# Attention stages of a two-layer kernel: divisions, first maxima and their rows rearranged

### Which function is being tuned?

```python
def layer0(x, gn_weight, gn_bias, qkv_weight, qkv_bias, proj_weight, proj_bias):
    xn = group_norm(x, gn_weight, gn_bias)              # x: (2, 256, 64, 64) float32, 32 groups
    qkv = einsum('oc,bchw->bohw', qkv_weight, xn) + qkv_bias
    q, k, v = split(qkv, 3), each as (b, 4 heads, 64, 4096)
    attn = softmax(einsum('bhdk,bhdq->bhkq', q, k) / sqrt(64), axis=-1)
    out = einsum('bhkq,bhdq->bhdk', attn, v)
    return x + einsum('oc,bchw->bohw', proj_weight, out) + proj_bias

def layer1(x, gamma0, beta0, w0, gamma1, beta1, w1):
    out = conv3x3(relu(batch_norm(x, gamma0, beta0)), mean(abs(w0)) * sign(w0))
    out = conv3x3(relu(batch_norm(out, gamma1, beta1)), mean(abs(w1)) * sign(w1))
    return out + x
```

### What was edited?

A first pair's column sums and division move from the second pair's projection stage into that pair's first query block, where every other block has them. In the stage, all 32 units of the first block come first, and three units of the second block behind them (before, four, among the others); in the query blocks the units run three ahead, and the negation falls into group 14 between that group's two units, where it stood in group 13. m_neg and the identity become fp16. The stage's rows are made in step 7 in the bank of an earlier v block, before the last v projection and no longer after it. In a first block's group 0 the products of both tiles precede the subtraction of the maxima. VectorE's split of the next pair's weights and input moves from groups 0 to 3 of a last block to groups 8 to 14, the input in halves.

```diff
@@ -68,14 +68,14 @@
 GROUPS_A = KT // 2
 
 
-LEAD = 2
+LEAD = 3
 ROWS_AT = GROUPS_A - 1
-NEGATE_AT = GROUPS_A - 1 - LEAD
+NEGATE_AT = GROUPS_A - 2
 
 
 def units_of(qb, group):
 
-    at = [(qb + 1) * UNITS + 2 * (group + LEAD) + i for i in range(2)]
+    at = [(qb + 1) * UNITS + 2 * group + LEAD + i for i in range(2)]
     return [(a // UNITS, a % UNITS) for a in at if a < NB * UNITS]
 
 
@@ -84,14 +84,12 @@
     return [(0, t * NB + kb) for t in range(QT)]
 
 
-def ahead(n):
-
-    return [(1, kb) for kb in n]
-
-
-STAGE_UNITS = (first_units(0) + first_units(1) + first_units(2) + ahead((0, 1)) + first_units(3) + first_units(4) +
-               ahead((2, 3)) + first_units(5) + first_units(6) + first_units(7))
-VISITS = [(2, 1, 2, 2)] + [(0, 1, 2, 2)] * 5 + [(0, 0, 0, 2), (0, 0, 0, 2)]
+AHEAD = [(1, u) for u in range(LEAD)]
+FIRST_UNITS = [unit for kb in range(NB) for unit in first_units(kb)]
+STAGE_UNITS = FIRST_UNITS + AHEAD
+VISITS = ([(2, 2, 1, 2, 2)] + [(0, 0, 1, 2, 2)] * 3 + [(0, 0, 0, 2, 2)] * 2 +
+          [(0, 0, 0, 0, 2), (0, 0, 0, 0, 1)])
+STAGE_ROWS = 2
 
 
 def visit_units(step, visit):
@@ -131,11 +129,17 @@
 NP = len(DIVIDE_AT)
 PS = TB // NP
 SUMS_AT = 2
+SPLIT_AT = 8
 
 
 def halves(it):
 
     return LAST_HALVES if it % NB == NB - 1 else DVE_HALVES
+
+
+def sums_left(it):
+
+    return it % (2 * NB) != 0
 
 
 def halves_until(it, kt):
@@ -443,7 +447,8 @@
         o_all = sb("o_all", [P, CB, N])
         m_part = sb("m_part", [P, 2, 2, UNITS])
         m_max = sb("m_max", [P, 2 * QT])
-        m_neg = sb("m_neg", [P, 2 * QT])
+        m_neg = sb("m_neg", [P, 2 * QT], F16)
+        ident16 = sb("ident16", [P, P], F16)
         max_pair = [g.ps_max, g.ps[:, 6:8, :]]
         acc_dve = g.ps_misc
 
@@ -467,6 +472,7 @@
         mx_ready, mx_used = sem("mx_ready"), sem("mx_used")
         m_max_done = sem("m_max_done")
         m_neg_ready = sem("m_neg_ready")
+        ident_ready = sem("ident_ready")
         m_rows_ready = sem("m_rows_ready")
         m_rows_done = sem("m_rows_done")
         out_ready = sem("out_ready")
@@ -550,9 +556,9 @@
             def split_x(it0, n):
 
                 pool.wait_ge(x_hi_ready, it0 + n + 1)
-                pool.wait_ge(x_lo_ready, it0 + n)
+                pool.wait_ge(x_lo_ready, (it0 + n) * CB)
                 nc.gpsimd.tensor_tensor(x_lo[:, n % HS], xn[:, n % XS], x_hi[:, n % HS],
-                                        ALU.subtract).then_inc(x_lo_ready, 1)
+                                        ALU.subtract).then_inc(x_lo_ready, CB)
 
             def sums(it):
 
@@ -702,6 +708,7 @@
                 nc.scalar.activation(x_hi[:, n % HS], xn[:, n % XS], ACT.Copy).then_inc(x_hi_ready, 1)
 
             act.sem_inc(o_copied, 1)
+            nc.scalar.activation(ident16[:], ident, ACT.Copy).then_inc(ident_ready, 1)
 
             for n in range(HS):
                 for c in range(CB):
@@ -747,7 +754,7 @@
             def project_k(b, hp, kb):
 
                 it0 = (b * 2 + hp) * NB
-                pe.wait_ge(x_lo_ready, it0 + kb + 1)
+                pe.wait_ge(x_lo_ready, (it0 + kb + 1) * CB)
                 if kb == 0:
                     pe.wait_ge(w_lo_ready, b * 2 + hp + 1)
                     pe.wait_ge(x1_ready, (b * NB + 1) * CB)
@@ -786,7 +793,10 @@
                     i = PLACE[unit]
                     if i == 1:
                         pe.wait_ge(o_copied, it0 + 1)
-                        pe.wait_ge(norm_done, it0 * NP + NP)
+                        if it0:
+                            pe.wait_ge(half_copied, it0)
+                        if it0 // NB % 2 == 0:
+                            pe.wait_ge(norm_done, it0 * NP + NP)
                     pe.wait_ge(q_hi_ready, it0 + unit[0] + 1)
                     pe.wait_ge(k_hi_ready, it0 + unit[1] % NB + 1)
                     pe.wait_ge(mx_used, it0 * UNITS + max(i, 1))
@@ -807,10 +817,11 @@
                     pe.wait_ge(mx_used, 1 + it0 * UNITS + PLACE[unit])
                     maximum(it0, unit, g.ps_max)
 
-            def max_rows(it):
+            def max_rows(it, into):
+                pe.wait_ge(ident_ready, 1)
                 pe.wait_ge(m_neg_ready, it + 1)
                 for h in range(2):
-                    last = mm(g.ps_misc[0:QT, h * P:(h + 1) * P], m_neg[:, h * QT:(h + 1) * QT], ident,
+                    last = mm(into[0:QT, h * P:(h + 1) * P], m_neg[:, h * QT:(h + 1) * QT], ident16[:],
                               start=True, stop=True)
                 last.then_inc(m_rows_ready, 1)
 
@@ -831,7 +842,7 @@
                               start=(kt == 0), stop=(kt == KT - 1))
                 last.then_inc(g.pv_done, 1)
 
-            def scores(it, qb, kt, first):
+            def products(it, qb, kt, first):
 
                 if kt >= 2 or not first:
                     pe.wait_ge(exp_done, it * KT + (kt - 1))
@@ -840,6 +851,9 @@
                     for h in range(2):
                         mm(g.ps_s[:, kt % 2, h], k[own[h], keys], q[own[h], cols(qb)], start=(k is k_hi and q is q_hi),
                            stop=False)
+
+            def shifted(it, qb, kt):
+
                 if kt == 0:
                     pe.wait_ge(m_rows_done, (it + 1) * 2)
                 for h in range(2):
@@ -853,18 +867,29 @@
                 for group in range(GROUPS_A):
                     kt = 2 * group
                     units = units_of(qb, group)
-                    scores(it, qb, kt, first)
-                    scores(it, qb, kt + 1, first)
+                    if first and group == 0:
+                        products(it, qb, kt, first)
+                        pe.wait_ge(m_rows_done, (it + 1) * 2)
+                        products(it, qb, kt + 1, first)
+                        for new in (kt, kt + 1):
+                            shifted(it, qb, new)
+                    else:
+                        for new in (kt, kt + 1):
+                            products(it, qb, new, first)
+                            shifted(it, qb, new)
                     maxima_of(it0, units[0:1])
                     if group == ROWS_AT and not last:
                         pe.wait_ge(half_copied, it + 1)
-                        max_rows(it + 1)
-                    if group == 1 and not first:
-                        pe.wait_ge(o_copied, it + 1)
+                        max_rows(it + 1, g.ps_misc)
+                    if group == 1:
+                        if first:
+                            pe.wait_ge(mx_used, 1 + it0 * UNITS + len(STAGE_UNITS))
+                        else:
+                            pe.wait_ge(o_copied, it + 1)
                     if group or not first:
                         for old in (kt - 2, kt - 1):
                             values(it * KT + old)
-                    if group == SUMS_AT and not first:
+                    if group == SUMS_AT and sums_left(it):
                         column_sums(it - 1)
                     maxima_of(it0, units[1:2])
                 if last:
@@ -891,22 +916,23 @@
                             project_k(b, hp, 0)
                             project_q(it0, 0)
                             project_k(b, hp, 1)
-                            if hp:
-                                column_sums(it0 - 1)
+                            first_maxima(it0, visit_units(step, 0))
                             project_q(it0, 1)
-                            first_maxima(it0, visit_units(step, 0))
+                            first_maxima(it0, visit_units(step, 1))
                         if step + 2 < NB:
                             project_k(b, hp, step + 2)
-                            first_maxima(it0, visit_units(step, 1))
+                            first_maxima(it0, visit_units(step, 2))
                             project_q(it0, step + 2)
-                            first_maxima(it0, visit_units(step, 2))
+                            first_maxima(it0, visit_units(step, 3))
+                        if step == NB - 1:
+                            pe.wait_ge(v_copied, 2 + it0 + step)
+                            max_rows(it0, g.ps[:, STAGE_ROWS])
                         project_v(b, it0, step)
-                        first_maxima(it0, visit_units(step, 3))
+                        first_maxima(it0, visit_units(step, 4))
 
                     pe.wait_ge(klo_done, 2 + it0 + NB)
                     pe.wait_ge(qlo_done, 2 + it0 + NB)
                     pe.wait_ge(v_copied, 2 + it0 + NB)
-                    max_rows(it0)
                     for qb in range(NB):
                         query_block(it0 + qb, qb)
 
@@ -956,13 +982,19 @@
 
             def split_x(pair, n):
 
+                for c in range(CB):
+                    split_part(pair, n, c)
+
+            def split_part(pair, n, c):
+
                 dve.wait_ge(x_hi_ready, pair * NB + n + 1)
-                dve.wait_ge(x_lo_ready, pair * NB + n)
```

(42 more changed lines are left out.)

### What did one profiled run look like?

The page is one execution under the profiler, slowest core; times in us unless marked ns, Lnnn a source line. Parts: engine busy times, 40 slices in busy tenths (PEclk is TensorE's granted clock), DMA queues, the critical chain, the costliest instruction groups (busy, mean ns, idle before and its releaser), DMA issues. The chain is left out here.

```text
span 2859.4 us, 43945 instructions
## 1 busy us (share of the span) xinstructions
PE 2749.1 (96%) x17188; PEld 1000.2 (35%) x17188; DVE 2155.3 (75%) x2548; ACT 1455.3 (51%) x1563; POOL 2031.5 (71%) x1196
## 2 busy tenths in 40 slices
PE   4999999998999999999999999989999999899898
PEld 2333333334333333334333333343333333344343
DVE  6788888747788888667888888477888884698785
ACT  4455555655555555645555556555555555254342
POOL 3688888895888888866888888958888888300022
PEclk9999999999999999999999999999999999999999
DMA  5100000001000000041000000000000000421022
GB/s 219 51 1 1 1 1 1 1 1 65 1 1 1 1 1 1 1 142 58 1 1 1 1 1 1 1 30 1 1 1 1 1 1 1 152 81 62 26 92 88
DMA packets 26821, 78.29 MB, mean 27 GB/s; under 512 B 1920, under 2 KB 2176, under 8 KB 25600
## 3 DMA queue, kind: packets, MB, share of 16 engines
q1 hardware_dynamic: 25648, 73.01, 7.2%
q10 hardware_dynamic: 976, 2.63, 0.3%
HBM read 58.86 MB, written 16.78 MB: 26 GB/s over the span
## 5 line engine op out<-in xcount | busy, mean ns | idle before, releaser
L571 POOL TENSOR_TENSOR acc_pool<-acc_pool,prob 128x512 f32<-128x512 f32 (+1 forms) x992 | 1762.5, 1777 | 297.5 <-ACT prob L636 178.7
L636 ACT ACTIVATE prob<-ps,exp_scale 128x1024 f32<-128x1024 f32 x1024 | 1093.2, 1111 | 980.0 <-PE ps L846 954.0
L937 DVE TENSOR_REDUCE m_part<-ps 128x2 f32<-128x1024 f32 x1024 | 1244.0, 1222 | 406.7 <-PE ps L800 382.8
L830 PE MATMUL ps<-prob,vals 128*64 128x512 f32 x4096 | 990.9, 605 | 0.0
L830 PEld LDWEIGHTS ps<-prob,vals 128*64 128x64 f32 x4096 | 248.7, 136 | 501.9 <-issue 366.5
L1025 DVE TENSOR_TENSOR ps<-ps,prob 128x512 f32<-128x512 f32 x500 | 345.6, 691 | 96.4 <-ACT prob L636 96.4
L800 PE MATMUL ps<-k_hi,q_hi 64*128 64x512 f16 x2048 | 390.8, 383 | 16.7 <-DVE m_part L937 9.6
L841 PE MATMUL ps<-q_hi,k_hi 64*128 64x512 f16 x2048 | 390.6, 378 | 5.0 <-ACT prob L636 4.7
L846 PE MATMUL ps<-m_rows,shift 64*128 64x512 f16 x2048 | 390.0, 378 | 1.6 <-DVE m_rows L983 1.5
L841 PE MATMUL ps<-q_lo,k_hi 64*128 64x512 f16 x2048 | 389.9, 377 | 0.0
L841 PE MATMUL ps<-q_hi,k_lo 64*128 64x512 f16 x2048 | 389.8, 377 | 0.0
(11 more groups left out here) (129 smaller groups left out, 1586.9 us busy)
## 6 DMA issues: line engine op xcount, KB each, us to landing
xt<-in_x SPq DMA_DIRECT2D x32, 512.0 KB, 4.6
xf<-in_x SPq DMA_DIRECT2D x4, 2048.0 KB, 16.4
xn<-in_x SPq DMA_DIRECT2D x16, 512.0 KB, 7.2
x_scratch<-y_tile SPq DMA_DIRECT2D x16, 512.0 KB, 5.4
rows<-x_scratch SPq DMA_DIRECT2D x8, 576.0 KB, 5.0
rows<-x_scratch SPq DMA_DIRECT2D x8, 544.0 KB, 4.8
xt<-x_scratch SPq DMA_DIRECT2D x4, 1024.0 KB, 5.1
y_tile<-x_scratch SPq DMA_DIRECT2D x4, 1024.0 KB, 5.2
```

The costliest lines, as they stand in the source:

```text
L571: nc.gpsimd.tensor_tensor(acc[:, part], acc[:, part], tile[:, part], ALU.add).then_inc(pool_add, 1)
L636: nc.scalar.activation(prob[:, n % PBUF], g.ps_s[:, kt % 2].rearrange("p h n -> p (h n)"), ACT.Exp, scale=g.exp_scale[:]).then_inc(exp_don ...
L830: last = mm(g.ps_o[own[h], :], vals[:, kt, own[h]], prob[:, n % PBUF, h * TB:(h + 1) * TB], start=(kt == 0), stop=(kt == KT - 1))
L937: v.tensor_reduce(m_part[:, block % 2, :, u], source, AX.X, ALU.max).then_inc(mx_used, 1)
```

### How fast was the old version?

| what | value |
|---|---|
| time, median of 3 runs (lowest to highest) | 2860.69 us (2858.8 to 2860.83) |
| the profiled execution's own time, and its span | 2861.23 us, 2859.4 us |
| PE busy (share of the span) | 2749.1 us (96%) |
| DVE, ACT, POOL busy | 2155.3, 1455.3, 2031.5 us |
| PE waits for m_neg at L813; for m_rows at L846 | 10.6 us in 4; 1.5 us in 3 |
| PE waits for m_part at L800 | 9.6 us in 28 |

### Did it help?

Change in run time: -1.4%.

The changed kernel takes 2819.32 us (median of 4 runs, 2817.66 to 2820.01) against 2860.03 us for the kernel before (4 runs, 2858.8 to 2860.83). The ratio is 0.9858 with a 95% interval of 0.9846 to 0.9871: 40.7 us less. The profiled execution took 2819.07 us, its span is 2817.3 us.

The account below looks back on a forecast made before the run. The prediction took TensorE, busy 96% of the span, to bound the kernel. Gains at stage tails, second pairs' heads and the rows' matmuls, about 41 us, less 6 us of new waits, gave net 35 us: 2826 us, range 2815 to 2842.

Parts of the forecast that it names:

- Tail of a stage: End of the four projection stages: waits for m_neg and m_rows and the slow matmuls go, 10.6 + 1.5 + 5 us.
- 6 us of new waits: Cost at the four stages: waits for values copies, and denser maxima in step 0 outrunning VectorE, 1.5 us per stage.
- Head of a second pair: Start of a second pair's stage, twice: TensorE's stop for the divisions and slow matmuls go, 6.8 + 5.8 us.
- The rows' matmuls: In 32 blocks: two fp16 passes, about 0.18 us, replace four fp32 passes of 0.53 us; 11 us gained.
- the later split of the next input: VectorE's split in a last block: the prediction gives it no term and no gain.
- The way to slower: Later blocks: negation too late, 28 waits of 2.6 us plus slow matmuls, 109 us, about 2929 us; slower 0.03.

### Why was the prediction right, and what it left out?

2826 us was forecast, in a range of 2815 to 2842, and 2819.32 us was measured. The kernel is faster because TensorE, which is busy for 97% of the span and sets its pace, lost fewer stretches to standing still and to the slow clock that follows (about 25 us), has 10 us less work of its own, and is no longer held up by GpSimd in three blocks (7 us). Put back one at a time in the changed kernel, the divisions at the head, the stage's order, the fp32 rows and the early split lengthened the stages and blocks of the trace by 13.4, 12.1, 10.5 and 6.8 us, 42.8 us in all; the change as a whole shortened the same stretches by 42.9 us, so little is left for its other parts. The medians fit less closely: they lie 10.1, 13.0, 10.2 and 4.5 us above the changed kernel's, 37.8 us in all against 40.7, taken in rounds in which the kernel before itself came out between 2856.53 and 2860.03 us.

**Tail of a stage.** The forecast was that the waits for m_neg and m_rows would go, 10.6 and 1.5 us, and with them the slow matmuls behind, 5 us; against that it put 6 us of new waits, 11 us net. With the old order alone put back, the four stages and their first blocks took 12.1 us more. The forecast cost was near as well: the new wait for the v copy is 1.8 us over four stages, and the waits for the maxima's reductions grew by 2.9 us. In the kernel before, the granted clock behind the m_neg waits was 0.57 to 0.70; in the run with the old order it fell behind three of four waits of 2.59 us and stayed 1.00 behind the other, so that this loss is a likely one and not a certain one. The four runs with the old order went from 2828.56 to 2835.46 us, and the traced one was the fastest.

**Head of a second pair.** The forecast was 6.8 us of waiting for the division plus 5.8 us of slow matmuls. With column sums and division back in the stage the two second pairs took 7.1 and 6.3 us more, 13.4 us. When TensorE filled the wait with 15 matmuls that nobody reads, the granted clock stayed at 1.00 instead of 0.56 and 4.5 us came back, so the slow matmuls came of standing still. The forecast sized that term too high, 5.8 us against 4.5: it took the whole slow stretch at half pace, while for a part of it TensorE would have waited for VectorE's reductions anyway (0.84 and 0.74 us for two units at full clock, 0.69 and 0.52 us at half). The wait itself it sized too low, 6.8 us: with the wait filled by matmuls each second pair still took 4.45 us more, 8.9 us in all. The two errors nearly cancel, 12.6 us forecast and 13.4 us measured. The Trainium skill, in "TensorE: Matmul & The Clock Gate", section "What's actually happening", gives TensorE two states, 1.2 GHz when idle and 2.4 GHz when busy; this trace agrees, with matmuls of 512 columns 0.43 us apart at the lower level and 0.215 us at the higher.

**The rows' matmuls.** The forecast was 0.35 us per block, 11 us. In fp32 four passes took 0.53 us, in fp16 two took 0.20 us; with fp32 alone put back, each block was 0.33 us longer and the kernel took 2829.51 us.

**What was left out.** The step that failed was to count the later split of the next input, in which VectorE subtracts the fp16 copy of the input from the input, as no gain at all. It is worth 6.8 us, and is most of why the time came out 7 us under the forecast. The early split took 10.2 us of VectorE at the start of a last block, reading two operands from SBUF. In that time GpSimd's additions and its copy took up to twice as long (2.14 us and not 1.26, 2.04 and not 1.04, 3.15 and not 2.35), and GpSimd, which adds the first eleven tiles of a last block whole, at 2.36 us each, began those additions 2.06 us later. Some 30 to 35 us into the block, ScalarE waited for buffers that GpSimd had not released, and TensorE for ScalarE, 1.7 us of the 2.27 us by which the block grew. With the split put back alone, the last block of each of the first three pairs took 66.1 us and not 63.85. Six reductions in its place, 6.85 us of VectorE with one operand, cost nothing: 63.85 us and 2818.99 us. The late split gets in GpSimd's way as well: its halves of 128x512 take 0.68 to 1.69 us, and GpSimd's additions of half tiles beside them 1.37 us in the mean, where they take 1.27 us in the last block of the fourth pair. It costs nothing there: GpSimd adds only half tiles by then, TensorE waits for none of it, and the block takes as long as the one that splits nothing, 63.85 and 63.84 us. The profile before had the signs: the last block of the fourth pair, which splits nothing, took 64.17 us there, the other three 66.4 us, and TensorE's waits for prob stood in these three, two in each:

```profile
PE ps L841 <- ACT prob L636: 4.7, 6, 1.1
```

The Trainium skill, in "SBUF — State Buffer", section "Who interferes with whom", says that a VectorE instruction with two inputs in SBUF contends with a GpSimd instruction that reads SBUF, and that tensor_reduce never does on trn2. Both runs agree.

**The way to slower.** The forecast named a negation that comes too late in every block, 109 us. It did not happen: between the blocks TensorE waits for m_neg nowhere, and two tiles of products with v, two units and two score tiles lie between the negation in group 14 and its use.

### What carries over to other kernels?

Where one engine is busy for 96% of the span, look at the short stretches in which it stands still, and at the pace of its work behind them: here a wait of 3.4 us in front of TensorE cost 6 to 7 us. Work moved off a stage's ends into blocks that have room for it was worth its whole wait, since the other engines had slack there: the block that took in the column sums and the division grew by 1.1 us, about what the column sums take on TensorE (1.08 us). When moving work between engines' idle times, compare the durations of the same instruction with and without the neighbour's: a free engine can still be an expensive place, if its reads hold up another one that others wait for.

### What did the runs show of the hardware that was not expected?

VectorE's split and GpSimd's additions took turns. At the start of the kernel before, with GpSimd idle, a split of 128x1024 took 1.22 us; in the run with the split put back, the three beside GpSimd's additions took 3.38, 2.08 and 1.84 us. There an addition and the first of these splits came so (start and duration):

```profile
568.30 2.63 POOL L577 TENSOR_TENSOR acc_pool<-acc_pool,prob 128x1024 f32<-128x1024 f32 x1
568.63 3.38 DVE L992 TENSOR_TENSOR x_lo<-xn,x_hi 128x1024 f16<-128x1024 f32 x1
```

The split ends 1.08 us behind the end of the addition, about as long as it takes alone, and GpSimd's next addition, begun at 571.01 us, ends 1.14 us behind the end of the split, where it takes 1.26 us alone. So the one that came second waited, and its wait shows as a longer instruction and not as idle time.

A tiny instruction can be caught in the same way. VectorE's negation of 128x8 elements has a median of 0.99 us in the changed kernel, where it was 0.20 us before, and of 0.98 us with m_neg in fp32, so it is not the type. It falls into an addition of GpSimd:

```profile
562.29 0.99 DVE L1008 TENSOR_SCALAR m_neg<-m_max 128x8 f16<-128x8 f32 x1
560.89 2.36 POOL L577 TENSOR_TENSOR acc_pool<-acc_pool,prob 128x1024 f32<-128x1024 f32 x1 [0.37 <-ACT prob L642]
```

In the traces before and after, all 28 negations inside the pairs end 0.02 to 0.03 us behind the end of the addition that was running when they began, and the four at the stages' ends, where GpSimd stands still, take 0.17 us. What differs is only how much of the addition was left. The negation reads one operand from SBUF, so reading only one did not keep it clear of GpSimd; no run varied this by itself. In the changed kernel TensorE never waits for it.

The half clock does not follow every wait of one length: in the run with the stage's old order it came behind three of four waits of 2.59 us.
